# A graph network kernel on one core: in the two attention walks GpSimd waits for a group's gathers to land before it issues the next group's

## The chip, the cores and the metric

The kernel runs on one core of one Trainium2 chip. The metric is the device time of one execution in microseconds. Before the change it is 4627.27 us, the median of 3 runs that lie between 4627.24 and 4627.39 us.

## The reference, cut to what matters

Four blocks run one after the other on `x`, 6250 nodes of 256 features, with 100,000 edges sorted by destination, all in float32; each block gets the layer-normalised `x` and its result is added to `x`. The first block is a graph attention network of two layers (2 heads of 128 features, then 1 head of 256), the second a mixture of experts, the third a weighted mean over neighbours with two dense layers, the fourth again a mixture of experts. The change touches only the edge part of the two attention layers:

```
z = (x @ W).reshape(num_nodes, heads, d)
el = jnp.einsum('nhd,hd->nh', z, a_l)
er = jnp.einsum('nhd,hd->nh', z, a_r)
e = el[src] + er[dst]
e = jnp.where(e > 0, e, NEG_SLOPE * e)
m = jax.ops.segment_max(e, dst, num_segments=num_nodes)
ex = jnp.exp(e - m[dst])
s = jax.ops.segment_sum(ex, dst, num_segments=num_nodes)
alpha = ex / s[dst]
msg = z[src] * alpha[:, :, None]
out = jax.ops.segment_sum(msg, dst, num_segments=num_nodes)
```

So for each edge a row of `z` is fetched by its source, weighted with a softmax over the edges of one destination, and summed into that destination.

## The kernel before

The program is eleven phases in a row, each with its own buffers and semaphores. Their engine programs are written out by hand, with semaphores between them; no scheduler decides an order. `edge_walk` is called twice, as the phases walk1 (table `z_two_heads`, rows of 262 floats, 2 heads) and walk2 (table `z_one_head`, rows of 259 floats, 1 head). Walk1 also computes the rows of the second layer, node tile by node tile, between its groups (the class `SecondRows`, called `node`). The mean walk of the third block, `mean_walk`, has the same form of gathers with code of its own, at L1883.

Edges are taken in tiles of 128, a group is 8 tiles (`GROUP_TILES`), a pair is two groups. There are 98 groups in a walk, numbered by steps `s`. The loops are unrolled over `UNROLL` = 8 groups; `Z` holds the gathered rows in 4 buffers of a pair each, so 8 groups can be in the buffers at a time.

On GpSimd, `gather(s, k)` fetches group `s` into the buffer place `k` = s mod 8. It waits for `done8` (the products of the step that used the place before) and for `idx_ready` (the row numbers, copied by ScalarE at L620), and issues 8 indirect DMAs (L606), one for each tile: 128 rows each, some 134 KB. Each of them adds 16 to the semaphore `gathered[k]` when it has landed, so a whole group adds 128. Nothing in it waits for a landing: GpSimd goes from the issue of one group straight to that of the next.

TensorE waits for a pair's two groups at `turn_el`, and turns one column of the rows with a transpose (L714). From there the scores go to VectorE (segmented maxima, `maxima`), back to TensorE (`turn_ends`, `turn_ins`, `columns`), to VectorE (`logits`) and ScalarE (`exps`, `scale`), and become the weights of the one-hot matrices with which TensorE sums the rows (`products`, L756) two pairs later. ScalarE then moves the window of 80 nodes out of PSUM and stores it (`window`, L652 and L654). SP loads each pair's destinations and reset marks (L560 to L566), up to three pairs ahead, and in walk1 also loads and stores the node rows.

Of the kernel before, what the change touches and what calls it, by code (L numbers as in the profile page):

```python
# [23 lines left out]
TILE, GROUP_TILES, WIN = 128, 8, 80  # L24
# [10 lines left out]
UNROLL = 8  # L35
# [430 lines left out]
def edge_walk(nc, keep, dram, name, table, heads, nodes=None):  # L466
# [11 lines left out]
    with Phase(nc, name) as ph:  # L478
# [46 lines left out]
        gathered = [ph.sem(f"gathered{k}") for k in range(UNROLL)]  # L525
# [14 lines left out]
        def turns(eng):  # L540
            return eng.value_load(keep["n0tab"][0:1, STEP_TAB:STEP_TAB + 1], min_val=LOOPS, max_val=LONG_LOOPS)
# [56 lines left out]

        @block.gpsimd
        def _(pool):  # L600
            def gather(s, k):
                pool.wait_ge(done8, s + 1)
                pool.wait_ge(idx_ready, s + 1)
                pool.sem_inc(pool_tick, 1)
                for t in range(GROUP_TILES):
                    pool.indirect_dma_start(  # L606
                        out=Z[k // 2][:, k % 2 * GROUP_TILES + t, :], out_offset=None, in_=table,
                        in_offset=bass.IndirectOffsetOnAxis(ap=idx[k][:, t:t + 1], axis=0)).then_inc(gathered[k], 16)
            n = turns(pool)
            gather(0, 0)  # L610
            gather(1, 1)
            with pool.Fori(0, n) as i:
                for j in range(UNROLL):
                    gather(i * UNROLL + (j + 2), (j + 2) % UNROLL)

        @block.scalar
        def _(act):
# [1965 lines left out]
```

## Time and profile before

| | us |
|---|---|
| median of 3 runs | 4627.27 |
| profiled execution, time | 4632.49 |
| profiled execution, span | 4630.7 |
| busy: TensorE matmul / weight load | 2951.7 / 2044.1 |
| busy: VectorE / ScalarE / GpSimd | 1619.9 / 1512.6 / 2600.0 |
| GpSimd, gathers of walk1 / of walk2 (784 each) | 746.9 / 746.7 |
| from the first gather to the end of the last: walk1 / walk2 | 985.60 / 985.34 |

The span is what the profiler records between the first and the last instruction; the terms of a sum are made against it. A busy time counts only execution: for an indirect DMA on GpSimd it is the time in which the descriptors are written, not that of the transfer, and what an engine waits for stands in the idle time ahead of an instruction, with what ended it ("issue" where nothing that the profile shows was waited for). The busy shares of the whole span mix phases with different limits, so the two walks are read by themselves.

### The profile page before, as it was taken

How to read it: one execution, taken by the hardware profiler on the slowest of the kernel's cores; microseconds unless marked ns; L12 is line 12 of the kernel's file. 1: busy time of each engine (PE TensorE's matmuls, PEld its weight loads, DVE VectorE, ACT ScalarE, POOL GpSimd, SP SyncE). 2: the span in 40 equal slices, each digit the busy share in tenths (PEclk: the TensorE clock that was granted, in tenths of full speed). 3: DMA queues.
4: the chain of work that ended last, by engine and by line, in shares of the span. 5: the costliest groups of instructions: out<-in, count | busy, mean ns of one | idle time of the engine just before them, and what ended most of it. 6: DMA issues, size and time to landing. Idle time of an engine off the chain costs nothing. (4 is left out here: it accounts for less than half of the span.)

```text
span 4630.7 us, 69063 instructions
## 1 busy us (share of the span) xinstructions
PE 2951.7 (64%) x15198; PEld 2044.1 (44%) x15198; DVE 1619.9 (35%) x5479; ACT 1512.6 (33%) x4827; POOL 2600.0 (56%) x2704
## 2 busy tenths in 40 slices
PE   3256767777536656666544888802667776663999
PEld 2145655555423333333333777701444443442666
DVE  5244444444223223223287111143232232323222
ACT  2133333333223233223210232212455555552233
POOL 1277777777277777777431222166777777770221
PEclk9668777787767777777756999956888888885999
DMA  5367777777355555555352666665555555552111
GB/s 168 90 134 147 146 144 142 148 147 145 71 134 130 130 131 131 130 130 132 99 158 73 182 203 190 193 177 162 147 147 144 146 148 148 145 144 63 58 54 53
DMA packets 402771, 621.34 MB, mean 134 GB/s; under 512 B 109544, under 2 KB 279692, under 8 KB 401874
## 3 DMA queue, kind: packets, MB, share of 16 engines
q0 software_dynamic: 132416, 371.60, 34.3%
q1 hardware_dynamic: 234066, 209.92, 16.0%
q10 hardware_dynamic: 36160, 38.56, 2.8%
q14 instruction: 104, 0.85, 0.1%
q8 instruction: 25, 0.41, 0.0%
HBM read 510.91 MB, written 108.89 MB: 134 GB/s over the span
## 5 line engine op out<-in xcount | busy, mean ns | idle before, releaser
L756 PE MATMUL walk_ps_part<-walk_rows,walk_whot 128*80 128x129 f32 (+1 forms) x4704 | 1019.2, 361 | 0.0
L606 POOL DMA_INDIRECT walk_rows<-z_one_head,walk_idx x784 | 746.7, 952 | 318.1 <-issue 232.5
L606 POOL DMA_INDIRECT walk_rows<-z_two_heads,walk_idx x784 | 746.9, 953 | 305.7 <-issue 234.7
L1883 POOL DMA_INDIRECT walk_rows<-h,walk_idx x784 | 744.6, 950 | 261.0 <-issue 238.0
L756 PEld LDWEIGHTS walk_ps_part<-walk_rows,walk_whot 128*80 128x80 f32 x4704 | 679.6, 174 | 213.4 <-issue 149.7
L2029 PE MATMUL walk_ps_part<-walk_rows,walk_whot 128*80 128x257 f32 x1568 | 518.6, 470 | 312.4 <-DMA walk_rows<-h,walk_idx 269.0
L714 PE MATMUL walk_ps_row_scores<-keep_ident,walk_rows 128*32 128x128 f32 (+1 forms) x98 | 36.4, 372 | 788.2 <-DMA walk_rows<-z_one_head,walk_idx 421.6
L2029 PEld LDWEIGHTS walk_ps_part<-walk_rows,walk_whot 128*80 128x80 f32 x1568 | 267.3, 185 | 494.3 <-issue 459.7
L643 ACT ACTIVATE walk_whot<-walk_hot,walk_w 128x80 f32<-128x80 f32 x1568 | 405.7, 347 | 20.8 <-ACT walk_w L634 20.8
L714 PEld LDWEIGHTS walk_ps_row_scores<-keep_ident,walk_rows 128*32 128x32 f32 (+1 forms) x98 | 9.9, 101 | 818.9 <-issue 818.9
L1562 POOL DMA_INDIRECT exp_h<-h,exp_idx x108 | 102.3, 948 | 417.3 <-DVE exp_idx L1624 336.3
L652 ACT ACTIVATE walk_window<-walk_ps_part 80x258 f32<-80x258 f32 (+1 forms) x196 | 75.0, 383 | 771.4 <-PE walk_ps_part L756 711.4
L1602 PE MATMUL exp_ps_hid<-exp_hT,exp_w 128*128 128x256 f32 x864 | 225.2, 395 | 52.4 <-DMA exp_b<-in_ffn_b 51.4
L1594 PE MATMUL exp_ps_y<-exp_w,exp_g 128*128 128x256 f32 x864 | 224.0, 382 | 0.0
L1575 ACT ACTIVATE exp_g<-exp_ps_hid,exp_b 128x256 f32<-128x256 f32 x216 | 102.4, 474 | 342.0 <-PE exp_ps_hid L1602 342.0
L1910 ACT ACTIVATE walk_whot<-walk_hot,walk_weight 128x80 f32<-128x80 f32 x784 | 206.9, 349 | 0.0
L1602 PEld LDWEIGHTS exp_ps_hid<-exp_hT,exp_w 128*128 128x128 f32 x864 | 163.8, 195 | 94.0 <-issue 56.6
L2415 PE MATMUL ffn_ps_hid<-keep_acc,ffn_w 128*128 (+1 forms) x416 | 185.8, 575 | 15.2 <-DVEq L2446 15.2
L2425 PE MATMUL ffn_ps_out<-ffn_w,ffn_g 128*128 128x256 f32 x784 | 185.3, 381 | 2.9 <-ACT ffn_g L2388 2.1
L2370 POOL DMA_DIRECT2D ffn_h<-h x13 | 9.7, 748 | 296.7 <-DVEq L2474 192.8
L2425 PEld LDWEIGHTS ffn_ps_out<-ffn_w,ffn_g 128*128 128x128 f32 x784 | 148.7, 191 | 59.6 <-issue 40.8
L1622 DVE COPY exp_hT<-exp_ps_t 128x512 f32<-128x512 f32 x54 | 37.3, 691 | 384.1 <-PE exp_ps_t L1586 384.1
(374 smaller groups left out, 4521.1 us busy)
## 6 DMA issues: line engine op xcount, KB each, us to landing
exp_w<-in_ffn_W SPq DMA_DIRECT2D x108, 512.0 KB
walk_dstB<-dst SPq DMA_DIRECT2D x208, 160.0 KB
agg<-walk_window ACTq DMA_DIRECT2D x198, 80.3 KB
y_slots<-exp_y SPq DMA_DIRECT2D x54, 256.0 KB, 2.3
walk_rows<-z_two_heads,walk_idx POOLq DMA_INDIRECT x784
walk_rows<-z_one_head,walk_idx POOLq DMA_INDIRECT x784
walk_rows<-h,walk_idx POOLq DMA_INDIRECT x784
agg<-walk_window ACTq DMA_DIRECT2D x99, 80.6 KB
```

The source lines that it names most:

```text
L606: pool.indirect_dma_start(out=Z[k // 2][:, k % 2 * GROUP_TILES + t, :], out_offset=None, in_=table, in_offset=bass.IndirectOffsetOnAxis(ap ...
L643: last = act.activation(S[k % HOTS][:, H - 1, t, :], S0[k % HOTS][:, t, :], ACT.Copy, scale=w[:, H - 1, col:col + 1])
L756: last = pe.matmul(P[k % 2][0:WIN, cols], S[k % HOTS][:, h, t, :], Z[k // 2][:, k % 2 * GROUP_TILES + t, h * HS:h * HS + HW], start=t == 0 ...
L1562: pool.indirect_dma_start(out=h[k][:, t, :], out_offset=None, in_=dram["h"], in_offset=bass.IndirectOffsetOnAxis(ap=idx[k][:, t:t + 1], ax ...
L1575: act.activation(g[k][:, hc, :], psH[hc % 2][:, 0:BLOCK], ACT.Gelu, bias=b1[k][:, hc:hc + 1]) \
L1594: last = pe.matmul(psY[k][t][:, 0:D], g[k][:, hc, t * 128:(t + 1) * 128], W2[k][:, hc, :], start=hc == 0, stop=hc == HC - 1)
L1602: last = pe.matmul(psH[hc % 2][:, 0:BLOCK], W1[k][:, hf, hc * 128:(hc + 1) * 128], hT[k][:, hf, :], start=hf == 0, stop=hf == HALVES - 1)
L1883: pool.indirect_dma_start(out=Z[k // 2][:, k % 2 * GROUP_TILES + t, :], out_offset=None, in_=table, in_offset=bass.IndirectOffsetOnAxis(ap ...
L1910: last = act.activation(S[k % HOTS][:, t, :], S0[k % HOTS][:, t, :], ACT.Copy, scale=weight[k][:, t:t + 1])
L2029: last = pe.matmul(P[k % 2][0:WIN, 0:HW], S[k % HOTS][:, t, :], Z[k // 2][:, k % 2 * GROUP_TILES + t, :], start=t == 0, stop=t == GROUP_TI ...
L2415: last = pe.matmul(psH[u % 2][:, 0:tiles * TILE], W1[:, q, hf, hc * 128:(hc + 1) * 128], acc[:, hf, bass.ds(c * FCH, tiles * TILE)], start ...
L2425: last = pe.matmul(psO[t][:, 0:D], g[u % 2][:, t * TILE:(t + 1) * TILE], W2[:, q, hc, :], start=u == 0, stop=u == UNITS - 1)
```

## The change

`gather` gets a third argument, `landed`. Ahead of its other waits it now waits until the semaphore of the buffer place before its own, `gathered[(k - 1) % UNROLL]`, has reached that count. The first gather of a walk has no such wait, the second waits for 16 x 8 = 128, and in the loop the count is 128 for each use of that place so far, the latest included. This is in `edge_walk` and so in both attention walks; `mean_walk` stays as it is. The number of gathers, their buffers and their order stay the same.

```diff
         def _(pool):
-            def gather(s, k):
+            def gather(s, k, landed):
+                if landed is not None:
+                    pool.wait_ge(gathered[(k - 1) % UNROLL], landed)
                 pool.wait_ge(done8, s + 1)
                 pool.wait_ge(idx_ready, s + 1)
                 pool.sem_inc(pool_tick, 1)
...
             n = turns(pool)
-            gather(0, 0)
-            gather(1, 1)
+            LANDS = 16 * GROUP_TILES
+            gather(0, 0, None)
+            gather(1, 1, LANDS)
             with pool.Fori(0, n) as i:
                 for j in range(UNROLL):
-                    gather(i * UNROLL + (j + 2), (j + 2) % UNROLL)
+                    gather(i * UNROLL + (j + 2), (j + 2) % UNROLL, i * LANDS + LANDS * (1 + (j + 1) // UNROLL))
```

## Rows read from the trace of the kernel before

**Rows 1.** Page, busy time by engine, and a costly group (count, busy, mean ns, idle).

```profile
PE 2951.7 (64%) x15198; PEld 2044.1 (44%) x15198; DVE 1619.9 (35%) x5479; ACT 1512.6 (33%) x4827; POOL 2600.0 (56%) x2704
...
L606 POOL DMA_INDIRECT walk_rows<-z_two_heads,walk_idx x784 | 746.9, 953 | 305.7 <-issue 234.7 <-ACT walk_idx L620 67.9 <-PE walk_ps_part L756 3.0
```

**Rows 2.** Stretches of walk1 and walk2: length, busy of PE, PEld, DVE, ACT, POOL.

```profile
200.13:1185.73 985.60, 666.55 (x4988) 534.69 (x4988) 446.15 (x1669) 340.56 (x1334) 746.90 (x784) 0.77 0.71 143
...
1265.21:2250.55 985.34, 573.50 (x3052) 317.50 (x3052) 289.15 (x1012) 290.42 (x1104) 746.72 (x784) 0.74 0.51 131
```

**Rows 3.** Waits of GpSimd, 210:1180 and 1275:2245: total, times, longest.

```profile
POOL walk_rows L606 <- issue: 231.7, 760, 0.3
...
POOL walk_rows L606 <- issue: 229.8, 754, 0.3
```

**Rows 4.** Timeline of walk1, end of a pair: start, duration, engine, instruction, [idle before].

```profile
601.20 0.95 POOL L606 DMA_INDIRECT walk_rows<-z_two_heads,walk_idx  x1 [0.30 <-issue]
602.45 1.06 POOL L606 DMA_INDIRECT walk_rows<-z_two_heads,walk_idx  x1 [0.30 <-issue]
...
604.14 0.37 PE L714 MATMUL walk_ps_row_scores<-keep_ident,walk_rows 128*32 128x128 f32 x1 [6.19 <-DMA walk_rows<-z_two_heads,walk_idx]
```

**Rows 5.** Timeline of walk1: last gather and transpose of the first and another pair.

```profile
219.15 0.95 POOL L606 DMA_INDIRECT walk_rows<-z_two_heads,walk_idx  x1 [0.30 <-issue]
...
222.01 0.37 PE L714 MATMUL walk_ps_row_scores<-keep_ident,walk_rows 128*32 128x128 f32 x1 [72.52 <-DMA walk_rows<-z_two_heads,walk_idx]
...
963.42 0.94 POOL L606 DMA_INDIRECT walk_rows<-z_two_heads,walk_idx  x1 [0.30 <-issue]
...
966.72 0.37 PE L714 MATMUL walk_ps_row_scores<-keep_ident,walk_rows 128*32 128x128 f32 x1 [6.95 <-DMA walk_rows<-z_two_heads,walk_idx]
```

**Rows 6.** Timeline of walk2: last gather and transpose of a long and a short pair.

```profile
1405.03 0.95 POOL L606 DMA_INDIRECT walk_rows<-z_one_head,walk_idx  x1 [0.31 <-issue]
...
1409.19 0.37 PE L714 MATMUL walk_ps_row_scores<-keep_ident,walk_rows 128*16 128x128 f32 x1 [8.46 <-DMA walk_rows<-z_one_head,walk_idx]
...
1947.48 0.95 POOL L606 DMA_INDIRECT walk_rows<-z_one_head,walk_idx  x1 [0.30 <-issue]
...
1950.38 0.37 PE L714 MATMUL walk_ps_row_scores<-keep_ident,walk_rows 128*16 128x128 f32 x1 [6.82 <-DMA walk_rows<-z_one_head,walk_idx]
```

**Rows 7.** DMA queues beside the gathers, 598:602, then 609:613; timeline of SP's loads.

```profile
q10 hardware_dynamic: 96, 0.08, 6.1%
...
q1 hardware_dynamic: 356, 0.30, 24.6%
...
606.69 0.35 SPq L560 DMA_DIRECT2D walk_dstB<-dst  x1
...
1442.25 0.34 SPq L560 DMA_DIRECT2D walk_dstB<-dst  x1
...
1448.40 0.37 PE L714 MATMUL walk_ps_row_scores<-keep_ident,walk_rows 128*16 128x128 f32 x1 [7.08 <-DMA walk_rows<-z_one_head,walk_idx]
```

**Rows 8.** Timeline of the expert stage, then of walk2's start: releases by VectorE, by ScalarE.

```profile
2544.74 0.69 DVE L1622 COPY exp_hT<-exp_ps_t 128x512 f32<-128x512 f32 x1 [10.38 <-PE exp_ps_t L1586]
2545.35 0.16 DVE L1624 COPY exp_idx<-keep_rows_of 128x2 int32<-128x2 int32 x1
...
2545.49 2.08 PE L1602 MATMUL exp_ps_hid<-exp_hT,exp_w 128*128 128x256 f32 x4 [0.78 <-DVE exp_hT L1622]
2546.32 0.94 POOL L1562 DMA_INDIRECT exp_h<-h,exp_idx  x1 [6.01 <-DVE exp_idx L1624]
...
1264.16 0.21 ACT L620 ACTIVATE walk_idx<-keep_src 128x8 int32 x1 [10.04 <-DVEq L819]
...
1265.21 0.95 POOL L606 DMA_INDIRECT walk_rows<-z_one_head,walk_idx  x1 [79.48 <-ACT walk_idx L620]
```

**Rows 9.** Expert gathers, issue to landing; then the combine's gathers (duration, min/median/max).

```profile
DMA to landing us min/median/max: 2.7/3.2/7.6
...
L1688 POOL DMA_INDIRECT comb_ya<-y_slots,comb_idx x112: 917/928/1698, 3021.1 to 3170.5; - x112
```

## The prediction

> **What bounds the kernel now.** I read the page first. GpSimd (POOL) is busy 56% of the span and TensorE 64% [rows 1], but those shares average over eleven stages, and the change touches two of them, the attention walks. So next the table of stretches for these two. Each holds 784 gather issues, which is 98 groups of 8; they take 985.6 us in the first walk and 985.3 us in the second [rows 2]. That makes 10.06 us a group in both, although TensorE is busy 666.6 us in the one and 573.5 us in the other and VectorE 446 and 289 us. A stage that costs the same with quite different work on every other engine is set by what is the same in both: GpSimd's issues. The waits of GpSimd say it too. Between 210 and 1180 us nearly all its idle time is "issue", 231.7 us in 760 pieces, which is 0.30 us each and is met ahead of every gather; the longest of them is 0.3 us, and the second walk reads alike [rows 3]. A gather is 0.95 us of issuing (746.9 us over 784) [rows 1] and 0.30 us ahead of it, so 8 x 1.25 = 10.0 us. TensorE is the one that waits: the sixteenth gather of a pair begins at 601.20 us, TensorE's first product with the pair's rows comes at 604.14 us after 6.19 us of idle time, and GpSimd has meanwhile gone on at 602.45 us [rows 4]. So GpSimd never stops, the other engines have some 6 us in each 20 us pair to spare, and every microsecond added to GpSimd's round appears in full in the time.
>
> **The change, part by part.** It takes nothing away. It puts one wait ahead of every group but the first of a walk: 97 waits in each of two walks, 194 in all. Today the next group's first gather starts 0.30 us behind the last one of the group before. With the wait it starts when that last gather has landed and GpSimd has answered the semaphore. Behind the waiting instruction on GpSimd stand only the 8 gathers of the next group; who waits for those is TensorE (the transpose at L714), and through it VectorE's and ScalarE's weights. Added time a group = (end of last issue to landing, as an engine sees it) + (what GpSimd answers later than that engine) - 0.30.
>
> First term. The trace marks landings by TensorE's transpose, which waits for a pair's two groups and for nothing later. In the first walk it comes 604.14 - (601.20 + 0.95) = 1.99 us after the end of the pair's last issue [rows 4]. I took this difference for all 49 pairs: 1.91 us for the first, which is about the shortest there is, 2.36 us for a long one [rows 5], 3.25 us once, at the walk's last pair; the mean is 2.04. In the second walk they spread from about 1.95 to 3.21 us [rows 6] over the 48 pairs that are recorded, again with a longer last one; the mean is 2.5.
>
> These are ends of pairs only. No engine waits for the middle group of a pair alone, so its landing must be bounded. Below: as at the end of a pair, 2.0 us. Above: it falls among other transfers. SP begins its loads 2.55 us after TensorE's transpose, at 606.69 us, and their bytes are on the engines when the middle group ends: queue 1 takes 24.6% of the 16 engines from 609 to 613 us, and has no row at all from 598 to 602 us, when the pair's last group is under way [rows 7]. If that added as much as the worst landing seen, a middle group would take about 3.2 us. I take the lower value, because the change moves these two apart. In the first walk SP's loads follow its store of the finished rows, which follows VectorE's weights of the previous pair, so they keep their place behind the previous transpose, some 22 us after it. The pair itself grows from 20.1 to about 25.3 us. The loads then come ahead of the next transpose or just behind it, and a middle group that ends some 10.5 us behind the transpose meets none of them. In the second walk the loads follow TensorE's columns: they begin at 1442.25 us, 6.1 us ahead of the transpose at 1448.40 [rows 7] and so some 14 us behind the one before it, and their bytes fall on the end of a pair; with the longer pair they too fall between group ends. So for the second walk I take 2.2 us, between its short ones, 1.95, and its mean 2.5.
>
> Second term. Nowhere in this trace does GpSimd begin a gather on a DMA's landing, so this is taken from two engines released by VectorE. In the expert stage VectorE's copy for TensorE ends at 2544.74 + 0.69 = 2545.43 us and TensorE starts at 2545.49, 0.06 us later. The copy for GpSimd ends at 2545.35 + 0.16 = 2545.51 and GpSimd's gather starts at 2546.32, 0.81 us later. At the start of the second walk ScalarE's copy of the indices ends at 1264.37 and the gather starts at 1265.21, 0.84 us later [rows 8]. So a gather begins 0.75 us later than TensorE would on the same kind of release. Bounds: 0 if the wait, standing by itself ahead of the gather, lets the launch be prepared; 0.9 if the 0.84 us grows by the two further waits between. I take 0.75, since all rows of a released gather read near 0.8.
>
> **Sum.** First walk 2.04 + 0.75 - 0.30 = 2.49 us, second walk 2.2 + 0.75 - 0.30 = 2.65 us. 97 x (2.49 + 2.65) = 499 us. The span of the profile becomes 4630.7 + 499 = 5130 us; the median of the runs shown lies 3.4 us below that span (4627.27), so 5126 us. Nothing is given back: the landing only paces what is already late, and the tails behind each walk's last gather do not change. The other engines need about 14 us of a 20 us pair, so a pair of 25 us lets none of them become the bound.
>
> The issue-to-landing time of this very gather, 2.94 us from the start of its issue [rows 4], can be held against a rule. The Trainium skill, "DMA: Bandwidth & Descriptors", "Anatomy of one DMA — SWDGE (gpsimd) path", fits a GpSimd DMA as 2.0 us plus bytes over 436 GB/s; for 134 KB that is an estimate of 2.31 us, and if it is counted from the start of the issue the sum would be some 375 us and the time near 5000 us. The row is longer by 0.6 us, and the sum goes by the row.
>
> **Rivals.** (1) GpSimd answers like TensorE: the 0.75 us is part of a launch that is prepared during the wait. Then 97 x (1.74 + 1.90) = 353 us, 4980 us. For it: in the stream the gap is 0.30 and not 0.8 us, so some of a launch does overlap. Against it: in all the releases that I read the launch took 0.80 us or more although GpSimd had been idle for microseconds [rows 8].
>
> (2) Landings get shorter, because at a group's end the queue runs empty and because the gathers meet fewer other transfers. The shortest gather in the quieter expert stage lands 2.7 us after its start of issue, 1.75 us after its end [rows 9]. Then 194 x (1.75 + 0.75 - 0.30) = 427 us, 5054 us. Against it: the first pair of a walk meets little else either, and takes 1.91 us [rows 5]. The same page of the Trainium skill, "Latency and other measured facts", says that a lighter load on HBM makes a DMA's fixed cost smaller; the spread of 1.95 to 3.21 us in the second walk agrees that load matters, and the 1.91 us of the first pair shows how little is left to gain.
>
> (3) Landings stay as they are or collide: a middle group of the first walk takes 3.2 us (mean with 2.04: 2.65), the second walk keeps 2.5 us. Then 97 x (3.10 + 2.95) = 587 us, 5214 us. It holds if the loads still fall on a group's end.
>
> (4) The other side, faster: transfers in flight hold GpSimd's issue back, and with an empty queue the 1.25 us of a gather shrinks. It decides in the kernel's favour only if a gather falls by more than 2.57 / 8 = 0.32 us, under 0.93 us. At 0.90 us a group would win 8 x 0.35 - 2.57 = 0.23 us, 194 times, 45 us: 4582 us. Against it: the fastest other stream of gathers, the combine's, has a median issue of 0.928 us and a shortest of 0.917 us [rows 9], which with 0.30 us ahead of it is still above 1.2 us.
>
> (5) It does nothing: the count waited for is reached a turn early. The count for step s-1 is 128 for each use of its buffer, i x 128 + 128 or + 256, which is exactly that of its last gather. 4627 us.
>
> **Chances.** Forecast 63%, (1) 10%, (2) 10%, (3) 15%, (4) 1%, (5) 1%. The predicted time is the forecast's, 5126 us. The range must leave out no more than 2 in 10. It reaches down to 5040 us (half of the restart hidden, 194 x 0.37 = 72 us less, is 5054; case (2) lies there too) and up to 5230 us for case (3); left out are (1), (4) and (5), 12%, and the edges. A measurement of this kernel tells 0.2%, 9 us, from no change. Slower by more than that: 0.98, within it 0.01, faster 0.01.
>
> **What would show it.** In the changed profile GpSimd's 0.30 us gap stays ahead of 7 of 8 gathers, and ahead of the eighth stands a wait for the DMA of walk rows of 2.6 to 3.1 us; issues stay at 0.95 us; each walk is about 240 to 260 us longer and everything outside them is unchanged; TensorE's idle time ahead of the transpose grows from 6 to about 11 us. A gap near 2.0 us would be rival (1); a pair's last and middle group with gaps a microsecond apart would be (3). Wrong altogether would be a walk that grows by less than 150 us.

## The result, and the profile after

The changed kernel takes 5323.12 us (median of 8 runs, 5316.22 to 5331.64); the kernel before, run beside it, 4627.61 us (4624.41 to 4630.08). The ratio is 1.1503, with a 95% interval from 1.1491 to 1.1516: 695 us slower. The prediction was 499 us slower, 5126 us, with a range that ended at 5230 us. The profiled execution has a span of 5333.5 us, 702.8 us more than before.

Where the time went, first by stretches of the changed kernel, walk1, what lies between the walks, and walk2 (length; busy time of PE, PEld, DVE, ACT, POOL; clock, DMA share, GB/s):

```profile
200.25:1638.26 1438.01, 669.60 (x4988) 536.97 (x4988) 450.39 (x1673) 341.47 (x1337) 744.85 (x784) 0.68 0.51 98
1638.26:1719.43 81.17, 42.93 (x273) 32.72 (x273) 15.19 (x79) 15.99 (x62) 0.00 (x1) 0.71 0.20 36
1719.43:2953.72 1234.29, 573.90 (x3052) 317.71 (x3052) 288.53 (x1012) 290.33 (x1104) 745.20 (x784) 0.69 0.40 105
```

Against [rows 2], walk2 is 1234.29 - 985.34 = 249 us longer, where 257 were predicted. Walk1 is 1438.01 - 985.60 = 452 us longer, where 242 were predicted. The two make 701 of the 703 us. Busy times are those of before on every engine, GpSimd's 745 us too, so only waits were added.

GpSimd's own waits in the changed kernel, first from 210 to 1635 us (walk1), then from 1730 to 2950 us (walk2): total, times, longest. They answer to [rows 3].

```profile
POOL walk_rows L608 <- DMA walk_rows<-z_two_heads,walk_idx: 410.8, 74, 9.4
POOL walk_rows L608 <- issue: 215.7, 678, 1.1
POOL walk_rows L608 <- PE walk_ps_part L759: 55.9, 20, 3.4
POOL walk_rows L608 <- ACT walk_idx L623: 8.4, 3, 2.9
```

```profile
POOL walk_rows L608 <- DMA walk_rows<-z_one_head,walk_idx: 235.6, 84, 3.4
POOL walk_rows L608 <- issue: 215.1, 676, 1.1
POOL walk_rows L608 <- ACT walk_idx L623: 35.4, 13, 2.8
```

Where several waits stand together the profile names only the last. It puts 23 of the 97 gaps of walk1 and 13 of those of walk2 down to TensorE's products or ScalarE's row numbers; they have the size of the quiet gaps put down to the DMA (3.4 us at most), and whether one of those engines lengthened any of them is not shown.

The wait on its own gathers has appeared, as forecast, but in walk1 one of them can take 9.4 us. Lines picked from the timeline of walk1 show which (start, duration, engine, instruction, idle time before it; SPq is SP's DMA queue):

```profile
572.72 0.37 PE L717 MATMUL walk_ps_row_scores<-keep_ident,walk_rows 128*32 128x128 f32 x1 [14.75 <-DMA walk_rows<-z_two_heads,walk_idx]
...
591.84 0.38 SPq L373 DMA_DIRECT2D z_one_head<-walk_n_z  x1
592.41 0.36 SPq L374 DMA_DIRECT2D er_one_head<-walk_n_parts  x1
594.01 0.35 SPq L368 DMA_DIRECT2D walk_n_agg<-agg  x1
595.07 0.95 POOL L608 DMA_INDIRECT walk_rows<-z_two_heads,walk_idx  x1 [0.30 <-issue]
595.98 0.35 SPq L560 DMA_DIRECT2D walk_dstB<-dst  x1
...
602.30 0.38 PE L717 MATMUL walk_ps_row_scores<-keep_ident,walk_rows 128*32 128x128 f32 x1 [14.68 <-DMA walk_rows<-z_two_heads,walk_idx]
603.07 0.95 POOL L608 DMA_INDIRECT walk_rows<-z_two_heads,walk_idx  x1 [7.05 <-DMA walk_rows<-z_two_heads,walk_idx]
...
615.45 0.94 POOL L608 DMA_INDIRECT walk_rows<-z_two_heads,walk_idx  x1 [2.69 <-DMA walk_rows<-z_two_heads,walk_idx]
```

The pair's last gather has been issued at 595.07 + 0.95 = 596.02 us. TensorE gets the pair at 602.30 us, 6.28 us later and not 2; GpSimd goes on 0.77 us after TensorE. Behind the middle group the gap is 2.69 us. Read over all groups from the same timeline, the gap behind a middle group has a mean of 2.76 us in walk1 and 2.85 in walk2; behind a pair's last group it is 2.74 us in walk2 but 7.07 us in walk1 (48 gaps: 2.7 or 2.8 us for the first three, 6.3 to 9.4 us for the rest).

The amount of data is not the reason. DMA queues of the changed kernel, 587 to 594 us and then 594 to 600 us (packets, MB, share of 16 engines):

```profile
q0 software_dynamic: 240, 0.67, 41.3%
q1 hardware_dynamic: 241, 0.13, 6.2%
...
q0 software_dynamic: 69, 0.21, 63.3%
q1 hardware_dynamic: 177, 0.12, 31.3%
```

In the first stretch a gather's packet takes 7 x 16 x 0.413 / 240 = 0.19 us. In the second it takes 6 x 16 x 0.633 / 69 = 0.88 us: the queue is busier and moves a third of the bytes. SP's own packets (q1) go from 0.03 to 0.17 us by the same working. So the gathers and SP's loads have both gone slow, some 2 us after SP's two stores of a node tile; this is called the slow spell from here on. And this slow spell was there before the change. The kernel before, 594 to 600 us and then 603 to 609 us, and its two stores:

```profile
q0 software_dynamic: 294, 0.81, 50.9%
...
q0 software_dynamic: 113, 0.33, 79.3%
```

```profile
584.31 0.37 PE L714 MATMUL walk_ps_row_scores<-keep_ident,walk_rows 128*32 128x128 f32 x1 [6.79 <-DMA walk_rows<-z_two_heads,walk_idx]
...
602.55 0.38 SPq L373 DMA_DIRECT2D z_one_head<-walk_n_z  x1
...
603.12 0.36 SPq L374 DMA_DIRECT2D er_one_head<-walk_n_parts  x1
```

That is 0.17 us a packet, then 0.67 us. There the spell fell on the beginning of a group, GpSimd went on issuing, and the queue made up for it before the group ended. The list of DMA issues of the kernel before had shown it (KB each, median us to landing): the load of node rows in walk1, and below it the same kind of load in the mean walk:

```profile
walk_n_agg<-agg SPq DMA_DIRECT2D x52, 129.0 KB, 6.7
walk_n_agg<-agg SPq DMA_DIRECT2D x52, 128.5 KB, 2.5
```

In the changed kernel the small store beside it has a landing time too, 6.1 us for 0.8 KB:

```profile
walk_n_agg<-agg SPq DMA_DIRECT2D x52, 129.0 KB, 6.9
er_one_head<-walk_n_parts SPq DMA_DIRECT2D x52, 0.8 KB, 6.1
```

### The profile page after: what moved, and what is told of

It is laid out like the page before. It is cut to its first block and busy times, and to the rows that moved or that the text cites. A ratio compares the mean times of both kernels' runs of the same rounds, so it can differ in the third digit from the quotient of the medians.

```text
span 5333.5 us, 69113 instructions
## 1 busy us (share of the span) xinstructions
PE 2945.4 (55%) x15198; PEld 2041.8 (38%) x15198; DVE 1620.5 (30%) x5479; ACT 1511.2 (28%) x4827; POOL 2597.0 (49%) x2704
## 5 line engine op out<-in xcount | busy, mean ns | idle before, releaser
L841 DVE TENSOR_TENSOR_SCAN walk_fmax<-walk_reset,walk_ps_row_scores 32x128 f32<-32x128 f32 (+1 forms) x98 | 40.0, 408 | 943.7 <-PE walk_ps_row_scores L717 943.7
L391 ACT ACTIVATE walk_n_hT<-walk_ps_n_t,walk_n_bcol 128x128 f32<-128x128 f32 x104 | 32.5, 363 | 647.9 <-PE walk_ps_n_t L410 647.8
```

## The experiments

Theory A: a wait costs some 2.5 us, the landing and GpSimd's answer. In walk1 there comes on top the slow spell, made by the store of the node tile's `parts` at L374 (128 rows of 6 bytes); the longer pair puts the pair's last group into it. The rivals: the wait instruction costs by itself; the other store (rows of 1036 bytes) or SP's loads make the spell; a pair's last group is slow whenever one waits for it. Runs with one time only are marked "one run"; they stand beside runs of the kernel before on the same chip, medians 4621 to 4624 us.

**e1_two_back.** The wait is kept, but for the group before the last.

```diff
-                    pool.wait_ge(gathered[(k - 1) % UNROLL], landed)
+                    pool.wait_ge(gathered[(k - 2) % UNROLL], landed)
...
-            gather(1, 1, LANDS)
+            gather(1, 1, None)
...
-                    gather(i * UNROLL + (j + 2), (j + 2) % UNROLL, i * LANDS + LANDS * (1 + (j + 1) // UNROLL))
+                    gather(i * UNROLL + (j + 2), (j + 2) % UNROLL, i * LANDS + LANDS)
```

> The changed kernel, but GpSimd waits for the group before the last one instead of the last. Theory A (the cost is landing time plus GpSimd's answer, behind an empty pipe): the awaited group ended its issue 10 us earlier, more than the 7 us of the worst gap in the changed kernel, so nothing is waited for and the time is 4627 us within 10 us. Rival B (the wait instruction itself, or the extra register work of the loop, costs): 194 waits keep a part of the 3.6 us each; even 0.3 us each would be 58 us, 4685 us or more.

Measured 4623.74 us, ratio 1.0002 (0.9991 to 1.0013). Its waits in walk1:

```profile
POOL walk_rows L608 <- issue: 229.7, 754, 0.3
POOL walk_rows L608 <- DMA walk_rows<-z_two_heads,walk_idx: 4.6, 15, 0.3
```

Nothing is over 0.3 us. 192 wait instructions with their counts cost nothing, so the 695 us come only where a landing is really awaited (with them a small cost behind such waits, 9 us a walk, told at the end). Even in the spell a group lands within the 10 us that the next one takes to issue.

**e2_er_64_bytes.** Only the size of the small store's rows is changed, with the load of walk2 reading the first 3 columns.

```diff
-        self.parts = [ph.sb(f"n_parts{k}", [TILE, 3], BF16) for k in range(2)]
+        self.parts = [ph.sb(f"n_parts{k}", [TILE, 32], BF16) for k in range(2)]
...
             dve.memset(self.z[k][:, D:D + 1], 1.0)
+            dve.memset(self.parts[k][:, :], 0.0)
...
-        "z1": scratch("z_one_head", [NODE_ROWS, D + 3]), "er1": scratch("er_one_head", [NODE_ROWS, 3], BF16),
+        "z1": scratch("z_one_head", [NODE_ROWS, D + 3]), "er1": scratch("er_one_head", [NODE_ROWS, 32], BF16),
```

> The changed kernel, but the three bf16 parts of each node row are stored as 64 bytes in a table of 64-byte rows, where they were 6-byte rows. In the changed kernel the gap behind a pair's last group is 7.07 us in walk1 and 2.79 us in walk2. Theory A (the 128 stores of 6 bytes, once for each node tile, slow all transfers for some 5 us, and a pair's last group lands in that time): walk1's gaps all fall to about 2.8 us, 44 x 4.3 = 190 us less, 5130 us. Theory B (the 1036-byte store of the rows does it): no change, 5320 us. Theory C (SP's loads of agg and of the destinations do it): no change, 5320 us.

Measured 5133.91 us, ratio 1.1111 (1.1093 to 1.1130), 189 us below the changed kernel. Its stretches of walk1 and walk2:

```profile
195.34:1449.49 1254.15, 668.38 (x4988) 535.81 (x4988) 453.78 (x1673) 341.48 (x1337) 745.82 (x784) 0.71 0.43 113
1518.78:2750.99 1232.21, 576.53 (x3052) 317.60 (x3052) 288.69 (x1012) 290.33 (x1104) 744.34 (x784) 0.69 0.39 105
```

GpSimd's wait for landings in walk1 (total, times, longest), and the node tiles' load and small store among the DMA issues (KB, us to landing):

```profile
POOL walk_rows L609 <- DMA walk_rows<-z_two_heads,walk_idx: 215.0, 70, 4.0
```

```profile
walk_n_agg<-agg SPq DMA_DIRECT2D x52, 129.0 KB, 2.4
er_one_head<-walk_n_parts SPq DMA_DIRECT2D x52, 8.0 KB, 3.0
```

Walk1 alone got shorter, from 1438 to 1254 us, and the gap behind a pair's last group fell from 7.07 to 3.22 us. The store moves ten times the bytes in half the time. The 1036-byte store and all of SP's loads are still there, so theories B and C fall as causes of the spell. The 3.22 us are still 0.5 us above walk2's 2.74; SP's loads, which fall on the same place, may be the reason, but no run took them away.

**e3_split_late.** The 6-byte store is kept but comes later, because VectorE makes the parts later.

```diff
-                if node and not first:
-                    node.split(dve, p - 1, (m - 1) % 2)
                 if turn is not None:
                     scores(p + 2, m + 2, s + 4, turn)
+                if node and not first:
+                    node.split(dve, p - 1, (m - 1) % 2)
```

> The changed kernel, but VectorE computes the parts of a node tile after the maxima of the next pair and not before them, so that SP's store of the node rows, and the load of agg behind it, come some 7 us later, behind TensorE's transpose. Theory A (a slow spell of some 5 to 7 us begins 2 us after the store, and it costs where it falls on a group's end): the store falls about 4 us behind the transpose, the spell from 6 to 12 us, on the end of the middle group (10.5 us): gaps behind a pair's last group fall to 2.8 us and those behind the middle group rise to 4 to 7 us; 5200 to 5320 us. Rival (the gap has to do with the pair's last group itself, whatever the store does): 7.07 us stays behind the pair's last group.

Measured 5136.3 us (one run): as good as without the spell, and better than I expected. The gap behind a pair's last group is 2.99 us in the mean, and behind a middle group it hardly rose (2.91 us, once 6.9 us). The timeline of walk1 tells why:

```profile
602.79 0.37 PE L717 MATMUL walk_ps_row_scores<-keep_ident,walk_rows 128*32 128x128 f32 x1 [11.38 <-DMA walk_rows<-z_two_heads,walk_idx]
603.55 0.94 POOL L608 DMA_INDIRECT walk_rows<-z_two_heads,walk_idx  x1 [2.76 <-DMA walk_rows<-z_two_heads,walk_idx]
...
614.86 0.38 SPq L373 DMA_DIRECT2D z_one_head<-walk_n_z  x1
615.42 0.36 SPq L374 DMA_DIRECT2D er_one_head<-walk_n_parts  x1
616.92 0.35 SPq L368 DMA_DIRECT2D walk_n_agg<-agg  x1
```

The store comes 12 us behind the transpose, later than I had placed it, when the middle group has been issued to its end. The spell then lies on the first half of the next group and is made good before that group ends, as in the kernel before. It is still there, as the landing of the agg load shows:

```profile
walk_n_agg<-agg SPq DMA_DIRECT2D x52, 129.0 KB, 5.8
```

So inside the walks the slow spell costs only where a group's end is awaited in it.

**e4_wait_at_fourth and e12b_fourth_er_32.** The wait is moved behind three gathers of the next group; e12b stores 32-byte parts as well.

```diff
-                if landed is not None:
-                    pool.wait_ge(gathered[(k - 1) % UNROLL], landed)
...
                 for t in range(GROUP_TILES):
+                    if t == 3 and landed is not None:
+                        pool.wait_ge(gathered[(k - 1) % UNROLL], landed)
+                        pool.sem_inc(pool_tick, 1)
```

> The changed kernel, but the wait for the group before stands ahead of the fourth gather of a group, not of the first, so that 3 gathers (3.75 us) are issued meanwhile. Theory A (2.7 us from the end of the last issue to the restart, and 7 us only where the slow spell falls on a pair's end, which it does only because the pair has grown): 3.75 us hide the 2.7 us, the pair stays at 20.1 us, the store stays behind the pair's end as in the kernel before, and the time is 4627 us within 15 us. Rival (a pair's last group takes 7 us to land whenever its landing is waited for): 7.07 - 0.30 - 3.75 = 3.0 us remain for 45 pairs, 4760 us.

> e4_wait_at_fourth with the parts stored as 32 bytes. e4 left 54 us in walk1, all ahead of the fourth gather. Theory A (these are the slow spell reaching over the 3.75 us of cover): they go, 4613 us (the time of the kernel before less the 10 us of walk1's tail, as in e5_before_er_64). Rival (the wait costs 50 us for another reason): 4665 us.

e4: 4682.36 us, ratio 1.0130 (1.0113 to 1.0147). Neither expectation fits: walk2 costs nothing (983.96 us), but walk1 grew by 53 us to 1038.41. Waits of e4 in walk1, then of e12b:

```profile
POOL walk_rows L609 <- DMA walk_rows<-z_two_heads,walk_idx: 65.3, 41, 2.7
```

```profile
POOL walk_rows L610 <- DMA walk_rows<-z_two_heads,walk_idx: 8.4, 26, 0.8
```

e12b: 4616.37 us, ratio 0.9994 (0.9984 to 1.0004). So the 53 us of e4 were the spell as well, reaching past the 3.75 us of cover in 40 of the groups, and the quiet gap of 2.7 us hides behind three more gathers (the longest wait left is 0.8 us, the walk 985.72 us long). Theory A holds, and my statement that the spell would stay clear of the group ends by itself was wrong here too.

**e6_wait_pair_end_only and e7_wait_middle_only.** Half of the waits each.

```diff
-                if landed is not None:
+                if landed is not None and k % 2 == 0:
```

> The changed kernel, with the wait only ahead of a pair's first group, so for the landing of a pair's last group (48 in each walk). Theory A (2.45 us of added gap in the quiet, 6 to 7 us where the slow spell is on the group's end; the last issue still ends some 20.5 us behind TensorE's transpose, inside the spell that starts 20.4 us behind it): walk2 48 x 2.45 = 118, walk1 43 x 6.3 + 5 x 2.45 = 283 us, 5025 us. Rival (each wait costs the same mean, 3.6 us): 96 x 3.6 = 346 us, 4970 us; a gap of 2.7 us behind every pair would be 4860 us.

> The changed kernel, with the wait only ahead of a pair's second group, so for the landing of a pair's middle group (49 in each walk). Theory A: the middle group ends 8 us behind the transpose, clear of the spell, each wait adds 2.45 us: 98 x 2.45 = 240 us, 4864 us. Rival (3.6 us each): 353 us, 4977 us.

e6: 5055.22 us; e7, with `k % 2 == 1`: 4943.01 us (one run each). Stretches of walk1 and walk2, of e6 and then of e7:

```profile
198.02:1489.80 1291.78, 657.00 (x4988) 527.47 (x4988) 450.45 (x1673) 341.43 (x1337) 745.73 (x784) 0.72 0.53 109
1570.65:2681.58 1110.93, 574.95 (x3052) 317.94 (x3052) 287.44 (x1012) 290.34 (x1104) 745.39 (x784) 0.71 0.44 116
```

```profile
199.03:1362.55 1163.52, 667.10 (x4988) 535.00 (x4988) 446.08 (x1661) 338.35 (x1325) 745.42 (x784) 0.73 0.60 121
1441.06:2562.31 1121.25, 579.73 (x3052) 318.23 (x3052) 287.89 (x1012) 290.39 (x1104) 746.19 (x784) 0.71 0.43 115
```

e6 lies 30 us above theory A's 5025 us and further from both rivals (4970 and 4860): 125.6 us more in walk2 for 48 waits (gap 2.76 us), 306 us in walk1 (gap 6.52 us). e7 misses theory A's 4864 us by 79 us and is nearer to the rival's 4977, but its gaps are not the same everywhere, as that rival has them. It costs 136 us in walk2 and 178 us in walk1, over the 120 that I expected of each: middle gaps of 3.09 us in walk2, and in walk1 2.7 and 3.6 to 6.8 us, mostly by turns (mean 3.97). In walk1 about every second middle group meets the spell: one ends 7 us behind a store at 599.90 us and its gap is 5.21 us, the next ends 15 us behind the store at 617.45 us and its gap is 2.76 us; what lengthens the 3.09 us in walk2 was not tried. The cost of a wait is not a number of its own, it depends on where the other transfers stand, and the waits move these.

**What makes the spell: e8_er_32_bytes, e9_er_8_bytes, e10_er_6_of_64.** e8 and e9 are e2 with rows of 16 and of 4 bf16. e10 stores 6 bytes in a table of 64-byte rows:

```diff
-        sp.dma_start(self.erd[bass.ds(row, TILE), :], self.parts[k][:, :]).then_inc(self.landed[k], 16)
+        sp.dma_start(self.erd[bass.ds(row, TILE), 0:3], self.parts[k][:, :]).then_inc(self.landed[k], 16)
```

> As e2_er_64_bytes, but rows of 32 bytes, 128 stores as before. If the number of small stores makes the spell, 32 bytes are as bad as 6 were, 5320 us (but 64 bytes were not, so this is unlikely); if a store of less than 64 bytes makes it, also 5320 us; if only very short or odd-sized ones do, 5130 us as with 64 bytes. I expect 5320 us.

> The changed kernel with rows of 8 bytes for the parts, stored in 8-byte pieces. If a piece that is no multiple of 4 bytes makes the slow spell (6 bytes did, 32 did not), 8 bytes are free of it: 5130 us. If pieces under some 32 bytes make it: 5320 us. The two are even for me.

> The changed kernel with pieces of 6 bytes as in it, but each in a row of its own of 64 bytes. Theory 1 (several engines write pieces of the same 64 bytes of HBM at a time, and these writes hold each other up): no spell, 5130 us. Theory 2 (a 6-byte piece is slow by itself): spell as in the changed kernel, 5320 us. I lean to theory 1, since packets of 6 bytes are short in the record.

All one run each: e8 5132.77 us, e9 5233.79 us, e10 5142.1 us. The landing time of the small store, e8, e9, e10:

```profile
er_one_head<-walk_n_parts SPq DMA_DIRECT2D x52, 4.0 KB, 2.9
```

```profile
er_one_head<-walk_n_parts SPq DMA_DIRECT2D x52, 1.0 KB, 4.8
```

```profile
er_one_head<-walk_n_parts SPq DMA_DIRECT2D x52, 0.8 KB, 3.0
```

My expectation for e8 was wrong: 32-byte rows are as good as 64. The deciding run is e10: pieces of the same 6 bytes, as many of them, by the same queue, and no spell, with each in 64 bytes of its own. So it is neither the size of a piece by itself nor the number of them; it goes with how densely they lie: 10 rows in 64 bytes give the full spell, 8 rows half of it (the gap behind a pair's last group is 5.19 us), 2 rows or 1 none. One rival stands untested: in e2, e8 and e10 every piece also starts at a multiple of 32 or 64 bytes from the table's start, in e9 and in the changed kernel most do not, and no run parts where a piece starts from how many share 64 bytes. That many of the 16 DMA engines write into the same few bytes of HBM at once is the explanation that I have for it; the traces do not show it directly, and by which mechanism other transfers suffer stays open.

The Trainium skill, "DMA: Bandwidth & Descriptors", "Specifications", puts the least size for full rate at 512 bytes and says that the engines read, modify and write below it. The runs agree only in part: the 6-byte rows do land late (6.1 us), but e8 and e10 are far below that size and slow nothing, and 6 bytes at 64-byte distance do as well as 64 bytes.

**The kernel before with wider parts: e5_before_er_64 and e11_before_all_er_32.** No wait; e5 has rows of 64 bytes as in e2, e11 has 32 bytes and does the same for the first layer's 12-byte parts.

> The kernel before (no wait), with the parts stored as 64 bytes as in e2_er_64_bytes. Theory A (the slow spell was there before the change too, but GpSimd did not wait for landings and the queue made it good before a pair ended): the time stays 4624 us within 10 us, while the gathers' packets lose their slow spell. Rival (the 6-byte stores cost time by themselves in the kernel before): some 44 x 1 us or more would go, 4580 us or less.

> The kernel before, with the parts of both attention layers in rows of 32 bytes (6 bytes for the second layer and 12 for the first). With the second alone the time was 0.21% less, all of it in the tail of walk1. If the 12-byte stores of the first layer's rows cost nothing, the same 4613 us; if they slow the phase that makes those rows, up to 10 us less, 4603 us.

e5: 4612.90 us, ratio 0.9979 (0.9970 to 0.9989). e11: 4604.30 us, ratio 0.9963 (0.9949 to 0.9977). e5 does not fit "no change" nor its rival. What lies between the walks, where the last node tiles are stored one after the other, in e5:

```profile
1181.13:1249.80 68.67, 43.05 (x273) 32.85 (x273) 18.01 (x86) 17.46 (x68) 0.00 (x0) 0.75 0.17 45
```

68.67 us, against 79.48 us from the end of walk1's gathers at 1185.73 us to walk2's first at 1265.21 us in the kernel before: there the loads and stores are the path, and the spell costs. Inside the walks it costs nothing (984.23 us for walk1). So e5 gains about 10 us. e11 is the fastest of all, but its interval overlaps that of e5, so it is not shown that the first layer's rows gained anything.

## Why the prediction was wrong, step by step

- **GpSimd's issues set both walks, and an added wait appears in full:** right. Outside the walks 2 us changed, and e1 shows that a wait which waits for nothing is free.
- **First term, the landing:** right in the quiet. Gaps of 2.7 us are 1.95 to 2.0 us of landing plus the answer. In walk2 2.2 + 0.75 us was forecast for the gap, and 2.80 us measured: the landing is 2.0 us, not 2.2. The 257 us against 249 are closer than the term deserves, since a cost of 9 us that was not foreseen (below) fills part of the difference.
- **Second term, GpSimd answers 0.75 us later than TensorE:** right. 602.30 to 603.07 us is 0.77 us. Rival (1) is out. Taking it from releases by VectorE and ScalarE [rows 8] worked for a DMA's release too.
- **The step that failed: that a pair's last group in walk1 lands in 2.04 us after the change because it did before.** That number was measured at a place in the pair where nothing disturbed it, and the change moves that place. I saw that group ends and SP's transfers would shift against each other [rows 7], but placed only the destination loads and took their bytes for the danger. What mattered was the store 4 us ahead of them. It begins some 18 us behind a transpose before the change and 19 us after it (572.72 and 591.84 us), so it stayed; but the pair's last issue now ends 23.3 us behind that transpose (596.02 us), 4 us after the store and in the middle of the spell. The prediction had put SP's loads ahead of the next transpose or just behind it, which is where the pair's last group now ends (595.98 and 596.02 us), but asked only what the middle group meets there. A mean of 7.07 us took the place of 2.79 behind the 48 pairs, 205 of the 211 us that walk1 is over its forecast. e2 and e3, each with one edit that leaves all waits in place, bring 5134 and 5136 us, 8 and 10 us from the forecast of 5126. That this is so close is partly luck: in e2 walk1 is 27 us over its forecast, walk2 10 us under, and the stretch between the walks is 10 us shorter.
- **Rival (3), a collision on the middle group at up to 3.2 us:** right that a landing can collide, wrong in the group (middle: 2.76 us), in the size and in the cause. The bound was the longest landing seen in the kernel before, and that was no upper bound: its pairs end just ahead of the spell, and no engine waits for a gather's landing inside it.
- **Rivals (2), (4), (5):** out as a whole. Of (2) a part came true: walk2's landings at a pair's end got shorter, from a mean of 2.5 to 2.0 us, but not to 1.75; whether the empty queue did it or SP's loads, which moved away from them, was not parted. A gather's issue keeps its 0.95 us. One small cost was missed: once in each turn of the loop but the first, the gap ahead of a group's second gather is 1.14 us, not 0.30 ("issue", longest 1.1, above), 11 times 0.84 us, 9 us a walk. Its cause is open; e1 and e7 do not have it.
- The forecast of "a pair's last and middle group a microsecond apart" as the sign of rival (3) was the right place to look: they lie 4.3 us apart.

## What to carry to other kernels

Before a wait for a landing is added, list every transfer of the loop with the time from its issue to its landing, and look for one that takes much longer than its twin elsewhere: 6.7 us against 2.5 us for 129 KB said that something slow stood beside it. A latency read where a queue runs ahead is a latency at one phase of the loop; a change that stretches the loop moves that phase, so price the wait at each place where the end of the group can come to lie. If a landing must be awaited, do it a few issues later: three gathers covered it without the spell (e12b), one group covered even the spell (e1).

## What was not expected of the hardware

Storing 128 rows of 6 bytes side by side into HBM took 6.1 us to land, and the gathers and SP's loads beside it were slow for some 5 us: a gather's packet took 0.88 us where 0.19 is usual. At 8 bytes side by side the effect was about half (4.8 us to land), at 32 bytes it was gone (2.9 us), and 6 bytes with 64 bytes of distance had none of it (3.0 us), though the number of stores was the same. Whether it is the sharing of the same bytes or where the pieces start was not parted, and how it slows other transfers stays open.
